# Feed-forward residual and bias folded into the product, its bank evicted by ScalarE, and softplus of two gates taken from |z|

**Profiler page.** The page is one execution under the profiler, slowest core; times in us unless marked ns, Lnnn a source line. Parts: engine busy times, 40 slices in busy tenths (PEclk is TensorE's granted clock), DMA queues, the critical chain, the costliest instruction groups (busy, mean ns, idle before and its releaser), DMA issues.

```text
span 1562.5 us, 25940 instructions
## 1 busy us (share of the span) xinstructions
PE 1307.9 (84%) x8328; PEld 811.3 (52%) x8328; DVE 1285.9 (82%) x3056; ACT 934.0 (60%) x2009; POOL 447.1 (29%) x442
## 2 busy tenths in 40 slices
PE   5898879788897988889798888979898897978684
PEld 3345546455554645556464555546455554645552
DVE  3667888878898887988889988889889898888666
ACT  3665565657576565756656675665657566565433
POOL 2102332313223232332423233242223324232322
PEclk8999998989899898999989998999889899899587
DMA  7010101111030111103012120301111030010101
GB/s 232 9 54 21 62 1 59 51 42 67 2 106 0 40 67 40 67 0 107 0 40 67 40 67 0 107 0 44 63 40 67 0 107 0 14 68 15 41 1 54
DMA packets 65643, 72.77 MB, mean 47 GB/s; under 512 B 5840, under 2 KB 38608, under 8 KB 65604
## 3 DMA queue, kind: packets, MB, share of 16 engines
q1 hardware_dynamic: 65604, 72.28, 14.0%
HBM read 55.50 MB, written 16.78 MB: 46 GB/s over the span
## 4 chain that ended last, share of the span: by engine, by line
PE 52%; DVE 28%; issue 9%; ACT 7%; DMA 2%; SPq 1%; POOL 1%; DVEq 0%; POOLq 0%; ACTq 0%
PE bank L542 7%; PE bank L543 7%; PE bank L544 7%; DVE m_parts L1429 3%; DVE soft L1331 3%; PE bank L677 3%; DVE neg_in L1358 3%; PE bank L679 3%; PE bank L678 3%; DVE x1T_lo L1391 2%; PE bank L716 2%; PE bank L717 2%; PE bank L718 2%; DVE hid L1363 2%; DVE xT_lo L1326 2%
## 5 line engine op out<-in xcount | busy, mean ns | idle before, releaser
L542 PE MATMUL bank<-xT_hi,w_hi 128*128 128x512 f16 x768 | 307.5, 400 | 3.8 <-DVE splus L1348 2.6
L543 PE MATMUL bank<-xT_lo,w_hi 128*128 128x512 f16 x768 | 306.9, 400 | 0.0
L544 PE MATMUL bank<-xT_hi,w_lo 128*128 128x512 f16 x768 | 305.8, 398 | 0.0
L1837 POOL TENSOR_SCALAR_AFFINE_SELECT dec<-dec 128x256 f32<-128x256 f32 x256 | 114.5, 473 | 422.7 <-ACT dec L1025 422.7
L1826 POOL TENSOR_TENSOR fgate<-splus 128x512 f32<-128x512 f32 x64 | 85.8, 1341 | 369.1 <-DVE splus L1348 238.8
L1454 DVE SCALAR_TENSOR_TENSOR wts<-bank,dec 128x384 f32<-128x384 f32 x256 | 137.0, 547 | 58.6 <-PE bank L658 52.1
L1023 ACT ACTIVATE dec<-bank,a_tok 128x256 f32<-128x256 f32 x256 | 122.2, 477 | 76.1 <-PE bank L642 75.6
L965 ACT ACTIVATE soft<-soft 128x512 f32<-128x512 f32 x192 | 118.3, 623 | 80.5 <-DVE soft L1331 80.5
L1854 POOL TENSOR_TENSOR hn<-hn,normw_bc 128x1024 f32<-128x1024 f32 x31 | 73.4, 2367 | 201.4 <-DVE hn L1507 201.4
L544 PEld LDWEIGHTS bank<-xT_hi,w_lo 128*128 128x128 f16 x768 | 78.3, 102 | 101.0 <-issue 17.8
L1331 DVE TENSOR_SCALAR soft<-soft 128x512 f32<-128x512 f32 x192 | 118.4, 623 | 10.5 <-ACT soft L958 10.3
(11 more groups left out here) (172 smaller groups left out, 3140.6 us busy)
## 6 DMA issues: line engine op xcount, KB each, us to landing
x_in<-in_x_dram SPq DMA_DIRECT2D x16, 1024.0 KB, 6.6
x_res<-in_x_dram SPq DMA_DIRECT2D x16, 1024.0 KB, 7.3
ctx_v<-in_ctx_dram SPq DMA_DIRECT2D x64, 256.0 KB, 3.3
out_dram<-x2b SPq DMA_DIRECT2D x15, 1024.0 KB, 6.0
x<-in_L_attn_W_f_dram SPq DMA_DIRECT2D x1, 1024.0 KB, 5.5
x2b<-in_L_attn_W_i_dram SPq DMA_DIRECT2D x1, 1024.0 KB, 9.9
hid<-in_L_attn_W_h_dram SPq DMA_DIRECT2D x1, 1024.0 KB, 13.1
x2b<-in_L_ffn_W_dram SPq DMA_DIRECT2D x1, 1024.0 KB, 8.2
```

The costliest lines, as they stand in the source:

```text
L542: pe.matmul(to[:, :], hi, xT_hi[:, part, :], start=(part == 0), stop=False)
L543: pe.matmul(to[:, :], hi, xT_lo[:, part, :], start=False, stop=False)
L544: mm = pe.matmul(to[:, :], lo, xT_hi[:, part, :], start=False, stop=(part == CH - 1))
```

**Old kernel.**

| what | value |
|---|---|
| median of 3 runs | 1564.81 us (1563.73 to 1566.9) |
| the profiled execution, its span | 1564.58 us, 1562.5 us |
| TensorE busy | 1307.9 us (84%), 8328 matmuls |
| VectorE busy | 1285.9 us (82%) |
| ScalarE busy | 934.0 us (60%) |
| GpSimd busy | 447.1 us (29%) |
| granted TensorE clock, mean | 0.901 |
| L1552, VectorE takes the product's bank | 64 times, median 0.682 us |
| L1429, VectorE rounds the row of maxima | 16 times, from 115.9 to 1483.6 us: shortest 0.291, median 3.519, longest 3.584 us |
| L1868, GpSimd adds the bias | 17 times, median 4.532 us |

**Task.**

```python
# x, ctx: (32, 256, 512) f32
f_pre, i_pre, h_pre = (x @ W.T + b for each of f, i, h)
diff = softplus(-f_pre) - softplus(-i_pre)
log_f, log_i = -softplus(diff), -softplus(-diff)
h = exp(scan of log_f, log_i + log_g(h_pre))          # along the sequence
x = layernorm(x + h)
x = layernorm(x + mlstm_attention(q=x, k=ctx, v=ctx)) # 8 heads, exp(log_D - rowmax) decays
lilora = up_aux @ (lora_up @ (lora_down @ down_aux))
x = layernorm(x + (x @ W.T + b + x @ lilora.T))       # W, b here: those of the feed-forward part
```

**Modification.** The feed-forward weight gets the identity added before it is split and scaled by 64, so the product holds x2 as well. Its bias, times 64, is kept as three bf16 parts in rows 0, 32 and 64 of a tile, and one matmul with a selecting matrix adds it to each of a pair's four tiles. ScalarE copies the bank out unscaled; the last norm's epsilon is multiplied by 64². GpSimd's addition is gone. For the gates f and i, ScalarE takes Abs, Exp and Ln, and VectorE forms max(z, bias) + soft; both sums carry the same kind of offset, and the difference gets the gap of the two biases as the bias of the next Exp. Their caps are gone; gate h keeps its own.

```diff
@@ preparation of the last weight
+                pe.matmul(to[:, c * P:(c + 1) * P], ident[:, :], ident[:, :], start=False, stop=False)
@@ f_last
-                pe.matmul(to[:, :], hi, w_hi[:, 3, part, :], start=(part == 0), stop=False)
+                if part == 0:
+                    pe.matmul(to[:, :], pick[:, 0, :], ffnb_parts[:, :], start=True, stop=False)
+                pe.matmul(to[:, :], hi, w_hi[:, 3, part, :], start=False, stop=False)
@@ ScalarE, gates
-                nc.scalar.activation(soft[:, c % 2, n, :], src[:, :], ACT.Exp, bias=bias[:, c:c + 1],
-                                     scale=-1.0 if n == 2 else 1.0).then_inc(e_ready, 1)
+                if n == 2:
+                    nc.scalar.activation(to, src[:, :], ACT.Exp, bias=bias[:, c:c + 1], scale=-1.0).then_inc(e_ready, 1)
+                else:
+                    nc.scalar.activation(to, src[:, :], ACT.Abs, bias=bias[:, c:c + 1]).then_inc(abs_ready, 1)
...
+                    nc.scalar.activation(to, to, ACT.Exp, scale=-1.0).then_inc(eabs_ready, 1)
+                    act.wait_ge(eabs_ready, q * (2 * CH) + (2 * c + n + 1))
                 nc.scalar.activation(to, to, ACT.Ln, bias=1.0).then_inc(ln_ready, 1)
...
-                nc.scalar.activation(to, to, ACT.Exp).then_inc(ez_ready, 1)
+                nc.scalar.activation(to, to, ACT.Exp, bias=bias_gap[:, c:c + 1]).then_inc(ez_ready, 1)
@@ ScalarE, new; twice among b_decay(q, 0, 2..3), twice among b_decay(q, 1, 1..2)
+            def f_take(q, t):
+                if t == 0 and (not isinstance(q, int) or q > 0):
+                    act.wait_ge(stored, q * 16)
+                act.wait_ge(ffn_full, q * TILES + (t + 1))
+                nc.scalar.activation(y3[:, t, :], Z[t % 2][:, :], ACT.Copy).then_inc(y3_done, 1)
@@ VectorE, gates (a_cap now for n == 2 alone: 4 a step in place of 12)
+                    V.scalar_tensor_tensor(out=to, in0=src[:, :], scalar=bias_in[:, n, c:c + 1], in1=soft[:, c % 2, n, :],
+                                           op0=ALU.max, op1=ALU.add).then_inc(done, 1)
@@ VectorE, f_out_stats
-                V.scalar_tensor_tensor(out=x2b[:, t, :], in0=Z[t % 2][:, :], scalar=1.0 / WSCALE, in1=x2b[:, t, :],
-                                       op0=ALU.mult, op1=ALU.add).then_inc(y3_done, 1)
-                steps.mark(V.bn_stats(stats3[:, t, :], x2b[:, t, :]))
+                steps.mark(V.bn_stats(stats3[:, t, :], y3[:, t, :]))
@@ GpSimd
-                G.tensor_tensor(x2b[:, at, :], x2[:, at, :], ffnb_bc[:, :, :].to_broadcast([P, n, D]), ALU.add)\
-                    .then_inc(x2b_ready, 1)
+            def ffn_bias():      # once, ahead of the steps: 64 * bias into three bf16 parts, 7 small operations
```

More of the change, by code:

```diff
@@ L138, in bass_decoder_postln @@
         neg_bh = sb("neg_bh", [P, CH])
+        bias_gap = sb("bias_gap", [P, CH])
         half_bh = sb("half_bh", [P, CH])
@@ L145, in bass_decoder_postln @@
         normw_bc = sb("normw_bc", [P, 1, D])
-        ffnb_bc = sb("ffnb_bc", [P, 1, D])
+        ffnb_parts = sb("ffnb_parts", [ROWS, D], BF16)
         w_hi = sb("w_hi", [P, 4, CH, D], F16)
@@ L198, in bass_decoder_postln @@
         x2 = sb("x2", [P, TILES, D])
-        x2b = sb("x2b", [P, TILES, D])
+        y3 = sb("y3", [P, TILES, D])
+        eps3 = sb("eps3", [P, 1])
         x2T_hi = sb("x2T_hi", [P, CH, TOK], F16)
@@ L210, in bass_decoder_postln @@
         rstd3 = sb("rstd3", [P, TILES])
-        w_in = [x2, x2b, hid, x2b]
+        w_in = [x2, y3, hid, y3]
         dec_flat = dec[:, :, :].rearrange("p h k -> p (h k)")
@@ L219, in bass_decoder_postln @@
         up_sb = dec_flat[:, 2 * D:2 * D + CH * UDIM].rearrange("p (c u) -> p c u", c=CH)
+        att_flat = att[:, :, :, :].rearrange("p b c e -> p (b c e)")
+        ffnb_row = att_flat[0:ROWS, 0:D]
+        ffnb_rest = att_flat[0:ROWS, D:2 * D]
         gate_rows = wts[:, :, :].rearrange("p h k -> p (h k)")[0:NGATE, 0:3 * D]
@@ L251, in bass_decoder_postln @@
         x1_kept = sem("x1_kept")
+        abs_ready = sem("abs_ready")
+        eabs_ready = sem("eabs_ready")
         e_ready = sem("e_ready")
@@ L294, in bass_decoder_postln @@
         x2_ready = sem("x2_ready")
-        x2b_ready = sem("x2b_ready")
+        row_zero = sem("row_zero")
+        ffnb_step = sem("ffnb_step")
+        ffnb_ready = sem("ffnb_ready")
         x2hi_ready = sem("x2hi_ready")
@@ L373, in bass_decoder_postln @@
             (normw_bc[:, 0, :], norm_w.partition_broadcast(P)),
-            (ffnb_bc[:, 0, :], ffn_b.partition_broadcast(P)),
             (lora_downT[:, :], lora_down.rearrange("r d -> d r")),
@@ L382, in bass_decoder_postln @@
             SMALL_DMAS.append((gate_bias[:, t, NH:NGATE], fgate_b.partition_broadcast(P)))
+        ROW_DMAS = [(ffnb_row[QUAD * j:QUAD * j + 1, :], ffn_b.rearrange("(o d) -> o d", o=1)) for j in range(PARTS)]
         @block.sync
@@ L399, in store_last @@
                     sp.wait_ge(out_ready, (PAIRS - 1) * TILES + t + 1)
-                    sp.dma_start(out_pairs[PAIRS - 1][:, t, :], x2b[:, t, :]).then_inc(last_stored, 16)
+                    sp.dma_start(out_pairs[PAIRS - 1][:, t, :], y3[:, t, :]).then_inc(last_stored, 16)
                 sp.wait_ge(last_stored, 16 * TILES)
@@ L404, in store @@
                 sp.wait_ge(out_ready, q * TILES + TILES)
-                sp.dma_start(out_pairs[q], x2b[:, :, :]).then_inc(stored, 16)
+                sp.dma_start(out_pairs[q], y3[:, :, :]).then_inc(stored, 16)
             def step(q):
@@ L433, in _ @@
                     sp.dma_start(to, src).then_inc(small_loaded, 16)
+            sp.wait_ge(row_zero, 1)
+            for to, src in ROW_DMAS:
+                sp.dma_start(to, src).then_inc(small_loaded, 16)
             load_x_res(0)
@@ L504, in prep_last @@
                     pe.wait_ge(w_loaded[3], 16)
+                    pe.wait_ge(ffnb_ready, 1)
                 if c >= 2:
@@ L957, in a_exp @@
                 act.wait_ge(ready, q * CH + (c + 1))
-                nc.scalar.activation(soft[:, c % 2, n, :], src[:, :], ACT.Exp, bias=bias[:, c:c + 1],
-                                     scale=-1.0 if n == 2 else 1.0).then_inc(e_ready, 1)
+                to = soft[:, c % 2, n, :]
+                if n == 2:
+                    nc.scalar.activation(to, src[:, :], ACT.Exp, bias=bias[:, c:c + 1], scale=-1.0).then_inc(e_ready, 1)
+                else:
+                    nc.scalar.activation(to, src[:, :], ACT.Abs, bias=bias[:, c:c + 1]).then_inc(abs_ready, 1)
             def a_soft(q, c, n):
                 to = soft[:, c % 2, n, :]
-                act.wait_ge(e_capped, q * (3 * CH) + (3 * c + n + 1))
+                if n == 2:
+                    act.wait_ge(e_capped, q * CH + (c + 1))
+                else:
+                    act.wait_ge(abs_ready, q * (2 * CH) + (2 * c + n + 1))
+                    nc.scalar.activation(to, to, ACT.Exp, scale=-1.0).then_inc(eabs_ready, 1)
+                    act.wait_ge(eabs_ready, q * (2 * CH) + (2 * c + n + 1))
                 nc.scalar.activation(to, to, ACT.Ln, bias=1.0).then_inc(ln_ready, 1)
@@ L981, in a_forget, with rstd @@
                 nc.scalar.activation(to, to, ACT.Exp, scale=-1.0).then_inc(fg_ready, 1)
-            def rstd(to, var, steps, ready):
-                steps.mark(nc.scalar.activation(to, var, ACT.Ln, bias=eps[:, 0:1]))
+            def rstd(to, var, steps, ready, floor_of=eps):
+                steps.mark(nc.scalar.activation(to, var, ACT.Ln, bias=floor_of[:, 0:1]))
                 steps.done()
@@ L1078, in f_out @@
                 for t in tiles_of(b):
-                    nc.scalar.activation(x2b[:, t, :], x2b[:, t, :], ACT.Identity, bias=shift3[:, t:t + 1],
+                    nc.scalar.activation(y3[:, t, :], y3[:, t, :], ACT.Identity, bias=shift3[:, t:t + 1],
                                          scale=rstd3[:, t:t + 1]).then_inc(out_ready, 1)
@@ L1084, in f_rstd3 @@
                 at = slice(tiles_of(b).start, tiles_of(b).stop)
-                rstd(rstd3[:, at], mv3[:, at, 1], steps, rstd3_ready)
+                rstd(rstd3[:, at], mv3[:, at, 1], steps, rstd3_ready, eps3)
             def prep_hi_of(to, k, scale, src):
@@ L1101, in _ @@
             act.preload_act_table_set("natural_log_exp_and_others")
-            act.wait_ge(bias_set, 4)
+            act.wait_ge(bias_set, 5)
             act.wait_ge(consts_set, 1)
@@ L1173, in step @@
                 b_decay(q, 0, 2)
+                if f:
+                    f_take(q - 1, 0)
                 if a:
@@ L1177, in step @@
                 b_decay(q, 0, 3)
+                if f:
+                    f_take(q - 1, 1)
                 if a:
@@ L1200, in step @@
                 b_decay(q, 1, 1)
+                if f:
+                    f_take(q - 1, 2)
                 if turn:
@@ L1203, in step @@
                 b_decay(q, 1, 2)
+                if f:
+                    f_take(q - 1, 3)
                 b_decay(q, 1, 3)
@@ L1236, in last_step @@
                 apply2(q, 1)
```

(91 more changed lines are left out.)

**Effect.** Run time stayed within half a per cent, up by 0.34%.

The changed kernel takes 1570.78 us (median of 20 runs, 1565.05 to 1574.42), the kernel before 1565.97 us beside it (20 runs). The ratio is 1.0034, with a 95% interval of 1.0022 to 1.0047: slower, by 0.34%. The forecast was 1511 us.

A forecast was written before the change was run, and what follows sets the result against it. TensorE was taken to set the pace, VectorE just behind. Gains of 3.0 and 2.5 us less costs of 1.6 and 0.3 gave 3.6 us a step, 54 us over 15 steps: 1511 us, range 1482 to 1546 us.

The forecast's parts named there:

- 1.6 us for the bias matmuls: On TensorE's path: four added matmuls a step at 0.40 us each, a cost of 1.6 us a step.
- The wait of 3.0 us for the x2 pieces vanishes: TensorE's wait for VectorE's x2 pieces: nearly all of its 3.0 us a step goes once GpSimd's bias addition is gone.
- 2.5 us a step from the caps taken away: VectorE ahead of the x1 and x pieces: eight fewer caps and four fewer bank evictions shorten TensorE's waits by 2.5 us.
- ScalarE has the room; 0.3 us a step: ScalarE, 60% busy, takes 7.4 us more a step; 0.3 us charged for work ahead of copies the pieces need.
- The strongest way to a slower kernel: ScalarE's 7.4 us land ahead of pieces and decays, TensorE waits, new matmuls stay unpaid: about 1589 us; slower had chance 0.05.

**Why the prediction was wrong.**

**The direction was wrong: 1511 us forecast, 1570.78 us measured.** The main cause is that the change traded TensorE's waiting for work at half clock. In the profiled executions TensorE's idle time fell by 37.9 us (254.6 to 216.7), and its busy time rose by 46.3 us (1307.9 to 1354.2), with the mean granted clock down from 0.901 to 0.876, 309 to 390 us at half. This hangs on the eight Exps of -|z| a step on ScalarE: with them left out the kernel took 1499.4 us, 0.955 of the kernel before. And that the half clock costs time is shown by a kernel with work added: with 14 matmuls a step that nobody reads, which shorten the gap ahead of a slow stretch from 4.2 to 2.1 us, it took 1537.0 us, 0.979 of the kernel before where the whole change took 1.003, and the half clock fell to 267 us.

**One step's sum, as forecast and as measured.** The forecast took off 3.0 us for the x2 pieces and 2.5 us for the caps, and added 1.6 us for the bias matmuls and 0.3 us for ScalarE: 3.6 us gained. Measured in a step of 92 us, before and after: 3.0 us gained at the x2 pieces, nothing from the caps, 0.9 us lost to the four bias matmuls (4 x 0.22), 0.7 us to a new wait that ScalarE's work brings (10.2 / 15), and 1.4 us to 3.4 us more at half clock (3.4 x 0.40, a price that is worked out below), a term that the forecast did not have. The sum is nothing.

**"The wait of 3.0 us for the x2 pieces vanishes": right.** It went from 44.7 to 1.3 us in all. Its cause was also right: VectorE's rounding, stretched from 0.29 to 3.52 us by GpSimd's bias addition, takes 0.29 us in every step now. The Trainium skill says in "SBUF — State Buffer", section "SBUF: two separate sides", that the two engines share a pair of ports as an exclusive lock, and that VectorE meets it in a 2-port mode or, against a GpSimd operation that reads SBUF, with two SBUF inputs. The traces agree: on the kernel before, the same rounding written with two SBUF operands took 3.65 us beside the addition.

**The feed-forward part as a whole was underrated rather than overrated.** With that part alone in the kernel it took 1500.8 us, 0.960 of the kernel before, more than the whole gain forecast: TensorE was idle 201.9 us in place of 254.6, and 252 us at half clock in place of 309. The four matmuls a step for the bias were charged 1.6 us. In steps of the same clock pattern their removal left the step at 92 us and TensorE's busy time at 82.0 against 82.3 us. The charge was too high: 0.40 us is the length of one matmul, but they start 0.22 us apart at full clock, so four cost 0.9 us. They matter otherwise: without them the kernel took 1536.5 us, and most steps came out at 88.7 in place of 92.2 us, because the long stretch at half clock behind the x1 gap (TensorE's wait of 4.2 us for the x1 pieces) became a short one.

**"2.5 us a step from the caps taken away": wrong.** The wait for the x1 pieces is 61.6 us before and after, to the tenth. The eight caps a step that went gave nothing elsewhere either: the whole change without its Exps, which has them out, took 1499.4 us, and the feed-forward part alone, which has them in, 1500.8 us. At the x1 pieces, the caps that went did not stand between GpSimd's two operations and the pieces; the two that stayed there do, stretched in the same way:

```profile
749.04 1.28 DVE L1441 TENSOR_TENSOR x1T_lo<-bank,x1T_hi 128x512 f16<-128x512 f32 x2
750.24 1.60 DVE L1381 TENSOR_SCALAR fgate<-fgate 128x512 f32<-128x512 f32 x1
751.76 2.56 DVE L1377 TENSOR_SCALAR soft<-soft 128x512 f32<-128x512 f32 x1
754.24 0.68 DVE L1441 TENSOR_TENSOR x1T_lo<-bank,x1T_hi 128x512 f16<-128x512 f32 x1
```

With the pieces put ahead of these two caps the kernel took 1574.1 us: a tiny operation ran into GpSimd instead (2.29 us), and TensorE waited for ScalarE a little later. The wait for the x pieces, also counted on, moved from 34.8 to 34.3 us.

**"ScalarE has the room; 0.3 us a step": the term that sank the sum.** ScalarE was 60% busy, which says nothing about the places where the work goes. Leaving out the eight Exps gave 1570.8 - 1499.4 = 71.4 us, or 4.8 us in each of 15 steps; only 0.7 us of that is the new wait told below, the rest is other idle time and, for the most part, the clock. One of them now stands between two copies that start the x1 pieces. ScalarE's timeline there, before and then after:

```profile
740.39 0.60 ACT L997 ACTIVATE x1T_hi<-bank 128x512 f16<-128x512 f32 x1 [0.49 <-PE bank L576]
740.89 0.62 ACT L965 ACTIVATE soft<-soft 128x512 f32<-128x512 f32 x1
741.41 0.62 ACT L973 ACTIVATE fgate<-fgate 128x512 f32<-128x512 f32 x1
742.13 0.60 ACT L997 ACTIVATE x1T_hi<-bank 128x512 f16<-128x512 f32 x1
```

```profile
745.57 0.60 ACT L1022 ACTIVATE x1T_hi<-bank 128x512 f16<-128x512 f32 x1
746.07 0.62 ACT L988 ACTIVATE soft<-soft 128x512 f32<-128x512 f32 x1
746.72 0.63 ACT L990 ACTIVATE soft<-soft 128x512 f32<-128x512 f32 x1
747.26 0.70 ACT L998 ACTIVATE fgate<-fgate,bias_gap 128x512 f32<-128x512 f32 x1
747.87 0.57 ACT L1022 ACTIVATE x1T_hi<-bank 128x512 f16<-128x512 f32 x1
```

From one copy to the next it was 1.74 us and is 2.30. VectorE did not wait for these copies, though: the second was done at 748.44 us, and VectorE came to the x1 pieces at 749.04, straight from other work. What held VectorE up was the Ln, which now comes behind an Exp. One such wait in this step, and the waits of all steps (total, times, longest) in the whole change and without the Exps; before the change they were 10.0 us in all:

```profile
745.17 0.75 DVE L1398 SCALAR_TENSOR_TENSOR splus<-bank,bias_in,soft 128x512 f32<-128x512 f32 x1 [0.49 <-ACT soft L990]
```

```profile
DVE splus L1398 <- ACT soft L990: 60.1, 69, 4.2
```

```profile
DVE splus L1396 <- ACT soft L988: 18.0, 23, 4.2
```

TensorE got a new wait of 10.2 us in 15 steps before its x1 transposes; without the Exps a single one of 2.0 us is left. Between the whole change and the one without the Exps, 26.2 us are idle time of TensorE, of which 8.2 us are this wait, and 41.6 us are the same 8400 matmuls at a lower clock.

**The step that failed deepest: matmuls were priced at a fixed duration.** The sum took waits off and left 400 ns a matmul; the gate matmuls came out at a mean of 414. Within one kernel, the feed-forward part alone, a step with 3.4 us at half clock took 84 us and one with 17.1 us took 89, with TensorE's busy time at 74.95 and 80.44 us and its idle time within 0.4 us: about 0.40 us for each us at half clock. The Trainium skill ("TensorE: Matmul & The Clock Gate", section "What's actually happening") describes a gate that is throttled by default and released by activity, and in its "Terms" puts the penalty of half rate at half of the throttled time; this trace comes near it, with 0.40. At 0.40 the 81 us more at half clock are 32 us (the profiled executions; by the mean clocks of all runs it is some 63 us more at half clock), and 64 bias matmuls at 0.22 us are 14 us. Together they are the 46 us by which TensorE's busy time rose, more than the 37.9 us gained from the waits.

**The strongest way to a slower kernel was right in its sign and its first link, and wrong in its route.** It had ScalarE's work land ahead of the pieces with the price in waits and new matmuls, 1589 us. ScalarE's work did land ahead of what VectorE and TensorE need, but against the kernel before TensorE's idle time still fell, by 37.9 us; most of the price was paid in the clock.

**Both halves do not add up.** The gates' part alone left the kernel before at a ratio of 1.0003, where the half clock came out at 288 us against 309 before. On top of the feed-forward part it took back 70 us. The prediction added up the terms of both halves, each priced on the kernel before.

**What stays open** is what decides between a stretch of 3.42 and one of 10.24 us behind the same gap of 4.2 us. Shown is only that both occur: it was 3.42 in most steps before, 10.24 in nearly all after, and without the bias matmuls it changes from step to step. What the gaps' places in the step have to do with it was not isolated. So it also stays open by which way the Exps bring the long stretches on. An experiment that removes the x1 gap by taking GpSimd's product and sum away from VectorE's caps was not made, nor one that removes the collision with the bias addition and nothing else: the attempt at it, with the rounding written in another form, left the wait where it was (48.8 us).

**What to carry to other kernels.**

Where matmuls wait often, read the granted clock behind each gap before summing up gains: price a matmul at the clock that it will have, and where one kernel shows steps of two lengths, compare their busy times to get that price. Charge an added matmul by the distance between two starts, not by its length. Time a change's halves alone before you keep both; here one half was worth 4%, and the other, which cost less than 0.4% by itself, took it all back. An engine at 60% has room on average only: what counts is whether its new work stands ahead of something that the pacing engine waits for.

**What the runs showed of the hardware that was not expected.**

- Slow stretches came in few lengths: nearly all between the first steps and the last were of 3.42, 6.84, 10.24 or 13.64 us, in every kernel here. A gap of 2.1 us was followed by one of 10.24 or 13.64 us, while a gap of 2.9 us was followed by none in most steps.
- The step of the whole change was 92.0 to 92.4 us long in all of 13 inner steps; the kernel before had ten of 92.0 to 92.6, and one each of 88.0, 88.2 and 92.9, with more idle time and, in most steps, less half clock. Two kernels with different work met at the same step.
- Added matmuls that nobody reads (14 a step) made a kernel 2.4% faster (1537.0 us, ratio 0.979 against 1.003), with the clock at 1.0 where it had been 0.5.
- A VectorE operation with two SBUF operands was held up by a GpSimd addition as long as the single-operand one (3.65 and 3.52 us), even one of 128x2 elements, for 2.29 us.
